# Three tiles of each layer norm on GpSimd, two projection groups issued earlier, weight loads three pieces ahead

### What does this kernel compute?

```python
# x: (16, 2048, 1024) float32; layernorm without scale over the last axis
r = sigmoid(layernorm(x) @ W_r.T);  i = sigmoid(layernorm(x) @ W_i.T)   # W_r, W_i: 1024 x 1024
log_a = 8 * r * log_sigmoid(lambd);  a = exp(log_a)
b = sqrt(max(1 - exp(2 * log_a), 0)) * (i * layernorm(x))
h_t = a_t * h_(t-1) + b_t                       # scan along the 2048 positions
x = x + h
# ternary weights: W / mean|W|, rounded to -1, 0, 1
u = gelu(layernorm(x) @ ternary(W_fc).T)        # W_fc: 4096 x 1024
x = x + (layernorm(u) * ln_w + ln_b) @ ternary(W_proj).T   # W_proj: 1024 x 4096
```

### What was edited?

Tiles 5, 6 and 7 of both norms go to GpSimd, with `t_r` as scratch; tiles 0 to 4 stay on VectorE. Groups 6 and 7 of the projection are issued in steps e = 5 and 6, and group 6 is evacuated in step 7. The loads of W_proj pieces in superblock 0 are split off; three are issued ahead of the wide layer, and then piece h + 3 in step h, before piece h is used.

```diff
     def emit_ln2_tile_one(c, xb, tok_bc2, tok_i7, tok_gbl):
-        b.wait("vector", tok_bc2)
-        b.wait("vector", tok_i7)
-        b.wait("vector", tok_gbl)
-        usewait("vector", ("tmp",))
-        tA = b.emit("vector", lambda E, c=c, xb=xb: E.tensor_tensor(tmp[:, :], xch(xb, c), rs_t[:, :], ALU.mult), inc="v")
-        b.wait("vector", tA)
-        tln2 = b.emit("vector", lambda E, c=c: E.tensor_tensor(lnch(c), tmp[:, :], mb_t[:, :], ALU.add), inc="v")
-        setfree(("tmp",), tln2)
+        eng, scr, inc, key = (("vector", tmp, "v", ("tmp",)) if c < 5 else
+                              ("gpsimd", t_r, "g", ("t_r",)))
+        b.wait(eng, tok_bc2)
+        b.wait(eng, tok_i7)
+        b.wait(eng, tok_gbl)
+        usewait(eng, ("lnbf",))
+        usewait(eng, key)
+        tA = b.emit(eng, lambda E, c=c, xb=xb, scr=scr: E.tensor_tensor(scr[:, :], xch(xb, c), rs_t[:, :], ALU.mult), inc=inc)
+        b.wait(eng, tA)
+        tln2 = b.emit(eng, lambda E, c=c, scr=scr: E.tensor_tensor(lnch(c), scr[:, :], mb_t[:, :], ALU.add), inc=inc)
+        setfree(key, tln2)
         return tln2
...
# emit_ln1: its eight tiles are changed in the same way
...
+    def emit_prep2b_load(i):
+        sl = i % 4
+        st = tstg[sl]
+        qeng = "sync" if sl % 2 == 0 else "gpsimd"
+        usewait(qeng, ("tstg", sl))
+        p2b_loads[i] = b.emit(qeng, lambda E, st=st, i=i:
+                              E.dma_start(st, WPT[128 * i:128 * (i + 1), :]), inc=f"d_stg{sl}", n=16)

     def emit_prep2b_piece(i):
         nonlocal tok_cw
         sl = i % 4
         st = tstg[sl]
-        qeng = "sync" if sl % 2 == 0 else "gpsimd"
-        usewait(qeng, ("tstg", sl))
-        tl = b.emit(qeng, lambda E, st=st, i=i:
-                    E.dma_start(st, WPT[128 * i:128 * (i + 1), :]), inc=f"d_stg{sl}", n=16)
+        tl = p2b_loads.pop(i)
...
+            if k >= 1 and 1 <= e <= 7:
+                emit_y_evac(k - 1, e - 1)
             if k >= 1 and 1 <= e <= 6:
-                emit_y_evac(k - 1, e - 1)
-            if k >= 1 and 1 <= e <= 4:
                 emit_y_group(k - 1, e + 1)
...
         tstat2 = emit_ln2_stat_chunk(k, xb, ND - 1)
-        if k >= 1:
-            emit_y_group(k - 1, 6)
-            emit_y_group(k - 1, 7)
         tok_bc2 = rows_and_bcast(tstat2, 2, rs_t, mb_t, prev_read=tok_ln1, prev_read_g=tok_ln1g)
...
         if k >= 1:
-            emit_y_evac(k - 1, 6)
             emit_y_evac(k - 1, 7)
...
         if k > 0:
             b.wait("tensor", tok_wfc)
+        else:
+            for i3 in range(3):
+                emit_prep2b_load(i3)
...
             if k == 0:
+                if h + 3 < NH:
+                    emit_prep2b_load(h + 3)
                 emit_prep2b_piece(h)
```

More of the change, by code:

```diff
@@ L288, in emit_prep2a_mid @@
         nonlocal tok_wfc, tok_thrp
+        ln2_toks = {}
         b.wait("tensor", gfc_state["last"])
@@ L292, in emit_prep2a_mid @@
         red_p = None
-        tln2 = None
         for i in range(32):
@@ L330, in emit_prep2a_mid @@
             if i % 2 == 0 and i // 2 < ND:
-                tln2 = emit_ln2_tile_one(i // 2, xb, tok_bc2, tok_i7, tok_gbl)
+                ln2_toks[i // 2] = emit_ln2_tile_one(i // 2, xb, tok_bc2, tok_i7, tok_gbl)
         tok_wfc = tok_wfc_pc[3]
@@ L339, in emit_prep2a_mid @@
         tok_x[1] = b.emit("sync", lambda E, d=dst1, s=src1: E.dma_start(d, s), inc="d_x1", n=16)
-        return (tln2, tln2)
+        return (ln2_toks[4], ln2_toks[7])
+    p2b_loads = {}
+    def emit_prep2b_load(i):
[5 more added lines that the diff above has]
+                              E.dma_start(st, WPT[128 * i:128 * (i + 1), :]), inc=f"d_stg{sl}", n=16)
     def emit_prep2b_piece(i):
@@ L568, in emit_ln1 @@
                                  prev_read_g=pr[1] if pr else None)
+        lt = []
         for c in range(ND):
[L570 to L577, removed]
+            eng, scr, inc, key = (("vector", tmp, "v", ("tmp",)) if c < 5 else
+                                  ("gpsimd", t_r, "g", ("t_r",)))
+            b.wait(eng, tok_bc1)
+            usewait(eng, ("lnbf",))
+            usewait(eng, key)
+            tA = b.emit(eng, lambda E, c=c, xb=xb, scr=scr: E.tensor_tensor(scr[:, :], xch(xb, c), rs_t[:, :], ALU.mult), inc=inc)
+            b.wait(eng, tA)
+            tln = b.emit(eng, lambda E, c=c, scr=scr: E.tensor_tensor(lnch(c), scr[:, :], mb_t[:, :], ALU.add), inc=inc)
+            setfree(key, tln)
+            lt.append(tln)
+        tok_ln1_of[k] = (lt[4], lt[7])
         free.pop(("lnbf",), None)
@@ L705, in build_nc @@
         else:
-            for c in range(ND):
-                tln2 = emit_ln2_tile_one(c, xb, tok_bc2, tok_ri[(k, ND - 1)][1], tok_gb_last)
-            tok_ln2 = (tln2, tln2)
+            lt = [emit_ln2_tile_one(c, xb, tok_bc2, tok_ri[(k, ND - 1)][1], tok_gb_last)
+                  for c in range(ND)]
+            tok_ln2 = (lt[4], lt[7])
         tok_ln2_of[k] = tok_ln2
         if k >= 1:
-            emit_y_evac(k - 1, 6)
             emit_y_evac(k - 1, 7)
```

### Where does the old version spend its time?

The page is one execution under the profiler, slowest core; times in us unless marked ns, Lnnn a source line. Parts: engine busy times, 40 slices in busy tenths (PEclk is TensorE's granted clock), DMA queues, the critical chain, the costliest instruction groups (busy, mean ns, idle before and its releaser), DMA issues.

```text
span 2539.7 us, 19883 instructions; the slowest of 8 cores (2528.9 to 2539.7 us)
## 1 busy us (share of the span) xinstructions
PE 1531.0 (60%) x5932; PEld 620.1 (24%) x6052; DVE 964.3 (38%) x1569; ACT 619.1 (24%) x1013; POOL 169.1 (7%) x196
## 2 busy tenths in 40 slices
PE   0332014444574867587757865786579566956697
PEld 0011001111131323232323322332234222412243
DVE  1424632333343344333433344325432544154422
ACT  0264220001042213221322233123312231223230
POOL 1111112221000000000000000000000000000000
PEclk9765557776697989788878977897789787978799
DMA  6554863333230213021312121212121122012104
GB/s 188 155 173 146 255 226 96 101 99 85 66 113 20 92 42 108 25 91 42 99 35 91 42 83 42 100 42 69 56 100 42 58 67 94 30 55 87 67 9 133
DMA packets 103744, 223.65 MB, mean 88 GB/s; under 512 B 34516, under 2 KB 34516, under 8 KB 103640
## 3 DMA queue, kind: packets, MB, share of 16 engines
q1 hardware_dynamic: 91352, 178.34, 21.9%
q0 software_dynamic: 12288, 44.05, 5.9%
HBM read 192.98 MB, written 29.37 MB: 88 GB/s over the span
## 4 chain that ended last, share of the span: by engine, by line
PE 48%; DVE 19%; ACT 11%; DMA 10%; issue 8%; POOL 3%; DVEq 1%; ACTq 0%; POOLq 0%; SPq 0%
PE pool L754 19%; PE pY L475 13%; PE pool L602 6%; DMA xb<-wfct 4%; DVE t_b L684 3%; POOL t_b L679 3%; PE pS L740 2%; PE pQ L742 2%; DVE ln_bf L575 2%; DVE tmp L573 2%; ACT t_a L643 2%; DVE tmp L281 2%; DVE ln_bf L283 2%; DVE t_q L668 2%; ACT t_r L640 1%
## 5 line engine op out<-in xcount | busy, mean ns | idle before, releaser
L754 PE MATMUL pool<-ln_bf,wfc_q 128*128 128x512 bf16 x2007 | 519.4, 404 | 98.7 <-DVE ln_bf L283 96.6
L475 PE MATMUL pY<-g_sb,wp_sl 128*128 128x512 bf16 x2012 | 471.1, 393 | 62.0 <-DVE tmp L497 45.0
L754 PEld LDWEIGHTS pool<-ln_bf,wfc_q 128*128 128x128 bf16 x2048 | 210.4, 103 | 375.9 <-issue 161.1
L762 ACT ACTIVATE g_sb<-pool 128x512 bf16<-128x512 f32 x256 | 152.8, 597 | 559.9 <-PE pool L754 547.9
L475 PEld LDWEIGHTS pY<-g_sb,wp_sl 128*128 128x128 bf16 x2048 | 205.9, 101 | 325.1 <-issue 101.0
L769 DVE TENSOR_TENSOR gsq<-g_sb 128x512 bf16<-128x512 bf16 x224 | 95.5, 426 | 374.9 <-ACT g_sb L762 363.2
L602 PE MATMUL pool<-ln_bf,wr_sl 128*128 128x512 bf16 x495 | 165.1, 488 | 112.1 <-DVE ln_bf L575 110.7
L555 PE MATMUL pS<-xbr,ones_bf 128*128 128x512 bf16 x58 | 29.2, 503 | 289.4 <-DVE sqr L549 289.4
L679 POOL TENSOR_TENSOR t_b<-t_q,ln_bf 128x512 f32<-128x512 f32 x64 | 73.8, 1152 | 1757.6 <-ACT t_q L673 1757.6
L637 ACT ACTIVATE t_r<-pool 128x512 f32<-128x512 f32 x64 | 38.1, 595 | 529.0 <-PE pool L602 529.0
L660 DVE SCALAR_TENSOR_TENSOR t_q<-t_a 128x512 f32<-128x512 f32 x64 | 44.3, 692 | 291.5 <-ACT t_a L648 291.5
(11 more groups left out here) (114 smaller groups left out, 1603.0 us busy)
## 6 DMA issues: line engine op xcount, KB each, us to landing
wp_sl<-wp_sc SPq DMA_DIRECT2D x128, 512.0 KB, 4.0
xb<-x SPq DMA_DIRECT2D x8, 2048.0 KB, 8.0
xb<-wfct POOLq DMA_DIRECT2D x32, 512.0 KB, 6.0
wr_sl<-wr_sc SPq DMA_DIRECT2D x64, 256.0 KB, 2.6
wi_sl<-wi_sc SPq DMA_DIRECT2D x64, 256.0 KB, 2.7
xb<-wfct SPq DMA_DIRECT2D x32, 512.0 KB, 5.8
y<-xb SPq DMA_DIRECT2D x8, 2048.0 KB, 7.4
t_a<-wpt SPq DMA_DIRECT2D x16, 512.0 KB, 4.2
```

Source lines behind the costliest of these rows:

```text
L475: fn = lambda E, kh=kh, sl=sl, bank=bank, first=(kh == 0), last=last: E.matmul(pY[bank][:, :], wp_sl[:, sl * 2048 + (kh % 16) * 128: sl * ...
L754: fn = lambda E, h=h, d=d, bank=bank: E.matmul(pool[bank][:, :], wfc_q[:, d * H + h * 128: d * H + h * 128 + 128], lnch(d), start=(d == 0) ...
L762: tge = b.emit("scalar", lambda E, h=h, bank=bank: E.activation(gch(h), pool[bank][:, :], AF.Gelu), inc="s")
```

### How long did it take before?

| what | value |
|---|---|
| time, median of 3 runs | 2542.59 us |
| profiled execution, its own time | 2541.28 us |
| its span, slowest core | 2539.7 us |
| TensorE busy (PE) | 1531.0 us, 60% |
| VectorE busy (DVE) | 964.3 us, 38% |
| ScalarE busy (ACT) | 619.1 us, 24% |
| GpSimd busy (POOL) | 169.1 us, 7% |
| mean granted TensorE clock, core 6 | 0.807 of full speed |
| share of the chain that ended last | PE 48%, DVE 19%, ACT 11%, DMA 10%, issue 8%, POOL 3% |

### What was predicted before the run?

TensorE, the busiest engine, was taken to stand waiting in three stretches; removing the waits gave 2542.6 - 110 - 81 - 70 = 2282 us, predicted as 2285 us, range 2245 to 2345.

### What happened to the run time?

The edit saved 6.7% of the run time.

The changed kernel takes 2372.46 us, median of 10 runs, beside 2542.99 us of the kernel before: ratio 0.9329, 95% interval 0.9316 to 0.9341. It is 170 us faster, and 87 us slower than predicted, outside the range. Some runs of most kernels here were 2 to 6% slower, with a lower granted clock on one die: the times given are medians of all runs of a kernel, the ratios compare only runs without this.

What follows compares the result with a forecast made beforehand.

Steps and rivals of the forecast that it cites:

- the earlier loads: W_proj quantization, first superblock: loads three pieces ahead cut a piece from 8.3 to some 4.7 us, 110 us saved.
- the earlier groups: Superblocks 1 to 7: projection groups 6 and 7 fill TensorE's idle time, 7 x 11.6 = 81 us saved.
- the tiles on GpSimd: Both normalizations: six of sixteen VectorE operations move to GpSimd, 4.7 us saved, 15 times, 70 us.
- a way to fail: First superblock: scattered stores keep it at its pace, one part of the 2570 us case.
- six on GpSimd at 1.15 us fit beside them: Both normalizations: six GpSimd operations take 7.4 us beside ten on VectorE at 8.0 us, instead of 12.7 us.
- The possibility: Both normalizations: GpSimd and VectorE slow each other to twice their time, +27 us; no chance of its own given.
- a path to no gain at all: Whole kernel: engines slow each other, groups lengthen steps, stores hold the pace: 2570 us; chances 0.02 within 2%, 0.01 slower.
- The part at the broadcast: Superblocks 1 to 7, before the norm: the broadcast follows its row at the low clock, 7.6 us saved each.
- The part in the steps: Superblocks 1 to 7, steps 5 to 7: now at the full clock, they give back about 4 us more each.

### Why was the prediction wrong?

**The direction held, the size did not.** The change was forecast to bring 2542.6 us to 2285, and 2372.46 us were measured: 260 us of gain had been added up from three terms and 170 us came. By kernels that leave out single parts, the earlier loads gave 123 us (110 forecast), the earlier groups 61 us (81 forecast), and the tiles on GpSimd cost 13 us where 70 us of gain were forecast. The last term is 83 of the missing 90 us.

**The main cause of the gain: W_proj's loads no longer stand in the loop.** A core works through eight superblocks of 512 positions, and in the first, superblock 0, the wide layer also quantizes W_proj in 32 pieces. There GpSimd issued a load only after the square of its step, and VectorE waited up to 11.5 us for it. With the loads issued three pieces ahead the stretch of the 32 pieces fell from 266 to 154 us in the changed kernel. With nothing else changed the kernel took 2421.28 us, against 2544.67 us on the same chip. The term was priced 13 us low. The pace had been read off one pair of pieces, 8.3 us a piece, and estimated at 4.7 us after the change (the forecast put 32 x 3.5 us down as 110; it is 112); over all pieces, medians of the eight cores, it was 7.7 us and became 4.0 us with the loads alone. That is 114 us in the loop, near the 110 forecast; 8.6 us more came ahead of it, as the first piece was scaled at 368.8 us and not at 377.4. TensorE, busy for 70% of the stretch and not 47%, was granted 0.82 of full speed in the changed kernel, where it had been 0.70 to 0.72. It was right that the loads leave the loop; that the scattered store becomes the next limit was seen only as a way to fail. It is what the chain shows, with 26% of the changed kernel's stretch, and it did not keep the old pace.

**The step that failed: of the sixteen operations of a norm, ten on VectorE take 8.0 us and "six on GpSimd at 1.15 us fit beside them".** That was to save 4.7 us in each of 15 norms. The split was priced with the durations that each engine has alone. Side by side, VectorE's operations take 1.56 us and not 0.69, and GpSimd's 1.52, and the norm takes 13.1 us where 12.6 us had been enough on VectorE alone. With all tiles back on VectorE and the rest of the change kept, the kernel took 2359.88 us. The spacing says how: VectorE starts an operation every 1.67 us while GpSimd works, so it does six of its ten in 10.0 us, and the other four take the usual 0.80 each, together 13.2 us. What was won by giving away six operations was lost by waiting. The possibility was named, with 27 us of cost, but within a path to no gain at all and with next to no chance; as a rival of its own it would have given 2282 + 70 + 27 = 2379 us, 7 us from the measured time. That closeness is partly luck: the split cost 13 us and not 27, and of the two other terms one was 13 us too small and one 20 us too large.

**What they wait for is shown by two kernels.** With VectorE's second input moved to PSUM and all else kept, its operations take 687 ns beside a busy GpSimd and the kernel takes 2300.69 us, 72 us less than the changed kernel (81 us by the ratios). With GpSimd on private copies of the two broadcast tiles, and VectorE still with two SBUF inputs, nothing changes: VectorE's operations take 1214 ns on average and GpSimd's 1523, as in the changed kernel, and the time is 2380.51 us. So what counts is where VectorE's second input lies, and not that both engines read the same tiles. The Trainium skill, page SBUF — State Buffer, section Who interferes with whom, states this: "A DVE instruction with two SBUF inputs contends with a GpSimd instruction that reads SBUF", as its second input comes through an interface that GpSimd shares, and an instruction with at most one SBUF input, outside the 2-port modes, does not contend. The traces agree on both, 1.56 us and 687 ns. The traced core of the kernel before does not show it: there GpSimd's 64 multiplications had VectorE waiting for each of them, and none took longer than 1157 ns.

**A second cost of the split was not in the forecast.** GpSimd issues half of the loads in superblock 0. With norm tiles in its list, a load of W_fc follows the one ahead by 3.98 us and not 0.57 us, and superblock 0 ends at 535.7 us; with the tiles on VectorE it ends at 525.0 us (medians of the cores). That is most of the 13 us. That it is the loads' delay is argued and not shown: it is read from the order of the list and from VectorE's waits for these loads, 46.9 us and not 29.2. The collision acts there too, as comparisons of W_fc pieces take up to 1.75 us and not 0.75 beside a tile on GpSimd. With VectorE's norm inputs in PSUM these comparisons still collide, and superblock 0 ends at 534.0 us. A kernel with the tiles on GpSimd and the loads elsewhere wasn't tried.

**The earlier projection groups did what was said, to three quarters.** They were to fill idle time of TensorE in steps 5 and 6 and to let the norm's broadcast start 7.6 us sooner. Each superblock from 1 on became 8.7 us shorter (seven periods: 1827 us with the loads alone, 1766 us with loads and groups), 11.6 us were forecast. The part at the broadcast held: in superblock 3 from the last statistics to the wide layer it was 30.5 us before and 23.6 us after, 23.1 without the 0.5 us that the split costs, so 7.4 us against a forecast of 7.6. The part in the steps fell short: about 4 us were to come back from steps 5 to 7 at the full clock, and in superblock 3 it was 2.7 us (44.8 to 42.1). Here are steps 4 to 7 of superblock 3 by windows (start:end, length, then busy time with counts of PE, PEld, DVE, ACT, POOL, then granted clock, DMA share, GB/s), first before, then changed:

```profile
1262.70:1275.80 13.10, 10.87 (x51) 4.79 (x51) 6.29 (x10) 4.84 (x8) 1.16 (x1) 1.00 0.40 120
1275.80:1289.60 13.80, 4.43 (x20) 1.75 (x19) 6.58 (x11) 4.84 (x8) 1.15 (x1) 0.71 0.24 78
1289.60:1304.10 14.50, 5.42 (x19) 1.99 (x18) 5.39 (x9) 4.84 (x8) 1.15 (x1) 0.74 0.00 0
1304.10:1320.60 16.50, 7.80 (x21) 2.58 (x21) 5.03 (x9) 4.84 (x8) 1.15 (x1) 0.60 0.00 0
```

```profile
1139.60:1153.10 13.50, 11.26 (x51) 4.88 (x51) 6.51 (x12) 4.84 (x8) 1.15 (x1) 0.97 0.38 117
1153.10:1167.50 14.40, 12.17 (x50) 5.13 (x50) 6.13 (x10) 4.84 (x8) 1.15 (x1) 0.91 0.33 110
1167.50:1180.60 13.10, 10.87 (x50) 4.83 (x50) 6.26 (x11) 4.84 (x8) 1.16 (x1) 1.00 0.01 1
1180.60:1195.20 14.60, 5.52 (x21) 1.74 (x19) 6.51 (x12) 4.84 (x8) 1.15 (x1) 0.70 0.00 0
```

The groups do fit, 50 matmuls in a step of 13.1 us at the full clock. But step 5 was granted 0.91 on average, after a step in which TensorE was busy 11.26 of 13.5 us, and took 14.4 us, 0.6 more than before without the group. Together the four steps took 57.9 us and now 55.6. Why the clock fell there isn't settled by these runs.

### What carries over to other kernels?

Work moved to an idle engine is not priced by what it costs there alone: if VectorE keeps two SBUF inputs beside GpSimd work that reads SBUF, expect both to stretch (1.56 and 1.52 us here) and the split to be worth nothing; let VectorE take one input from PSUM where it already lies there, and the split pays (here from 2359.88 to 2300.69 us, 59 us, and 66 us by the ratios). Before giving compute to an engine that also issues loads, look at what stands behind it in its list. The surest gain in this profile was a load that is issued only inside the loop that waits for it: moving the issue three iterations ahead gave 123 of the 170 us.

### What did the runs show of the hardware?

- VectorE and GpSimd, both with two fp32 128x512 SBUF inputs: 1.56 us beside 1.52 us. VectorE alone: 0.69 us. VectorE with one input in PSUM: 687 ns beside GpSimd at 1268 ns.
- GpSimd's two-input operation took 1268 ns with two fp32 inputs, free of the collision, and 1152 ns where the second input is bf16; the forecast had taken the second for both. No run separates the type of the input from VectorE's presence.
- VectorE operations that are not of this kind were slowed too in superblock 0 beside norm tiles on GpSimd: the comparison of a W_fc piece, one SBUF tensor input, 128x1024 fp32, took up to 1.75 us and not 0.75. In the changed kernel (ns, minimum/median/maximum; first and last start us):

```profile
L319 DVE TENSOR_SCALAR qn_buf<-xb,thr x32: 746/752/1748, 238.0 to 363.5; 128x1024 bf16<-128x1024 f32 x32
```

The Trainium skill, page SBUF — State Buffer, section Who interferes with whom, counts `tensor_scalar` among the operations that can enter a 2-port mode and then contend; at 0.75 us for 1024 elements the trace agrees, as the add with two inputs takes 0.69 us for 512.

- The earlier loads bring such a collision of their own. The scaling of a W_proj piece (one SBUF tensor input, 128x1024 bf16) now falls beside GpSimd's squares: it takes 1.26 us there and 0.48 alone, on average 775 ns and not 494 (core 6, loads alone and before). The squares rise from 1036 to 1194 ns (core 2, loads alone).
- TensorE's granted clock was 0.91 over a step of 14.4 us that followed one with 11.26 us of work in 13.5 us, and 1.00 over the next, of 13.1 us.
